# Second attention of a gated two-layer block: ScalarE's wait for the read-back moved from the first to the fourth copy, and the first copy placed directly behind the last exponential

## The chip, the cores and the metric

The kernel runs on one core of a Trainium2 chip. The metric is the device time of one execution in microseconds (us). Each of the core's engines takes its instructions strictly from its own list: TensorE (PE; its weight loads are shown apart as PEld), VectorE (DVE), ScalarE (ACT), GpSimd (POOL) and SyncE (SP, which here only issues DMA transfers). Engines meet through semaphores: an instruction can wait until a counter has reached a value, and what stands behind it on the same engine waits as well.

## The reference, cut to what matters

The network applies to `x` (64 rows of a batch, 128 positions, width 128) an attention by feature maps, a mixture of experts, a second attention with relative positions, and a second mixture of experts. Each is added to `x` times the tanh of a gate. The change lies in the second attention, whose queries come from the normalized `x` and whose keys and values come from a context of 77 positions:

```
q, k, v = (x_norm @ Wq + bq), (ctx @ Wk + bk), (ctx @ Wv + bv)      # split into 16 heads of width 8
scores  = einsum('bhqd,bhkd->bhqk', q, k) + einsum('bhqd,qkd->bhqk', q, rel_key_table[ids])
attn    = softmax(scores / sqrt(8))
out     = einsum('bhqk,bhkd->bhqd', attn, v) + einsum('bhqk,qkd->bhqd', attn, rel_value_table[ids])
x       = x + tanh(g_xattn[1]) * (out @ Wo + bo)
```

The last term of `out` are the relative values: each query position has its own table of 77 value vectors.

## The kernel before, in words

The second attention handles one batch row n at a time, in slots: slot n issues pieces of rows n-4 to n+4 on each engine, in an order that is written out by hand in one function `slot` per engine. Slots -4 to 3 and 60 to 67 are unrolled; slots 4 to 59 are a loop of two slots per turn. Tiles have two buffers, chosen by the parity p of the row. Nothing reorders an engine's list.

A row's scores are made in four quarters u (four groups of eight query positions each). For each quarter TensorE forms the scores (`scores`, L1557 and L1559, 20 matmuls), VectorE takes the row maximum (`row_max`, L1864) and subtracts it (`subtract_max`, L1871), ScalarE takes the exponential (`exp`, L1699), TensorE turns it (`turn`, L1568), ScalarE and VectorE write its high and low half in 16 bits (`high_prob`, L1706, and `low_prob`, L1878), and TensorE multiplies by the value tables (`relative`, L1579, 12 matmuls). The product is in one PSUM bank, `a_rel`, for every quarter in turn, so ScalarE copies it out (`copy_relative`, L1718, into `a_rel_all`) before TensorE may write the next quarter.

When all four quarters are copied, SyncE writes `a_rel_all` to DRAM in eight transfers (`write_relative`, L1498; semaphore `r_out`) and reads it back in another layout (`read_relative`, L1504; semaphore `r_in`), and GpSimd adds it to the other half of the output (`add_relative`, L1778). The DRAM buffer and `a_rel_all` also have two copies by parity. So row n may overwrite `a_rel_all` only when the writes of row n-2 are done (`r_out`), and its writes may overwrite DRAM only when the read of row n-2 is done (`r_in`). SyncE waits for the fourth copy before it issues a row's writes, and ScalarE's waits stand ahead of a copy, so that either copy can carry the wait for `r_in`.

For a later row, n+3 in slot n, ScalarE applies the normalization (`normalize`, L1693, for row n+4), TensorE turns it (`prep_turn`, L1522), ScalarE copies the high half (`copy_xn`, L1667, tile `a_xt_high`) and VectorE subtracts it to get the low half (`low_xn`, L1837, tile `a_xt_low`). `low_xn(n+3)` stands in VectorE's list behind `subtract_max(n, 3)`, `low_prob(n, 0)`, `low_prob(n, 1)` and a residual addition, and ahead of all of the maxima and subtractions of row n+1 but none of row n.

On TensorE, the pieces around the change stand in this order: `scores(n+1, 0)`, the output projection of row n-3, `scores(n+1, 1)`, `relative(n, 0)`, two turns. `scores(n+1, 1)` writes the PSUM bank that `subtract_max(n, 3)` reads, so it waits for that subtraction (semaphore `shifted`), as `exp(n, 3)` does on ScalarE. In the last lines of ScalarE's slot, `exp(n, 3)` is followed by `normalize`, `copy_xn` and `copy_relative(n, 0)`, and the next slot begins with `high_prob(n, 2)`.

Of the kernel before, what the change touches and what calls it, by code (L numbers as in the profile page):

```python
# [53 lines left out]
def wait(eng, sem, value):  # L54

    if isinstance(value, int) and value <= 0:
        return
    eng.wait_ge(sem, value)  # L58


def inside(n, lo, hi):

    return lo <= n < hi if isinstance(n, int) else True


def slots(eng, first, lo, hi, last, body):

    for n in range(first, lo):
        body(n, n % 2)
    if hi > lo:  # L70
        with eng.Fori(0, (hi - lo) // 2) as i:
            for r in range(2):
                body(2 * i + (lo + r), (lo + r) % 2)
    for n in range(max(lo, hi), last):
        body(n, n % 2)
# [1308 lines left out]
def relative_attention(nc, B, io, x_all, stats, mean, rstd, xn_shift, ident, gates, ctx_t, tables, q_dram, r_dram):  # L1384
# [6 lines left out]
    with ExitStack() as ctx:  # L1391
# [80 lines left out]
        with nc.Block(name="a1") as block:  # L1472
# [184 lines left out]
            @block.scalar  # L1657
            def _(act):
                act.wait_ge(weights_in, 16 * len(WEIGHTS))
                act.wait_ge(weights_ready, 1)  # L1660
                nc.scalar.activation(w_out[0][:, :], w_o[:, :], ACT.Copy).then_inc(w_out_high, 1)

                def copy_xn(n, p):
                    if inside(n, 0, B):
                        act.wait_ge(xn_t, n + 1)
                        wait(act, proj_ready, n - 1)
                        nc.scalar.activation(xt[p][0][:, :], prep_ps[:, 0:P], ACT.Copy).then_inc(xt_high, 1)  # L1667

                def high_parts(n, p):
                    o = 1 - p  # L1670
                    if inside(n, -2, B):
                        act.wait_ge(proj_ready, n + 3)
                        if inside(n + 1, 0, B):
                            wait(act, score_ready, 4 * n)
                            last = nc.scalar.activation(k_t[o][0][:, :], prep_ps[:, K_COLS], ACT.Identity,
                                                        bias=b_k[:, 0:1])
                        if inside(n, 0, B):
                            wait(act, mix_ready, n - 1)
                            last = nc.scalar.activation(value[p][:, :, 0:HD],
                                                        prep_ps[0:KC, V_COLS].rearrange("k (h d) -> k h d", d=HD),  # L1680
                                                        ACT.Copy)
                        if inside(n + 2, 0, B):
                            wait(act, q_out[p], (n + 2 - p) * 8)
                            nc.scalar.activation(q_parts[p][:, 0, :], prep_ps[:, ROW_COLS], ACT.Copy)
                            wait(act, q_head_ready, 2 * n + 2)
                            last = nc.scalar.activation(q_t[p][0][:, :], prep_ps[:, Q_COLS], ACT.Identity,
                                                        bias=b_q[:, 0:1])
                        last.then_inc(proj_high, 1)

                def normalize(n, p):  # L1690
                    if inside(n, 0, B):
                        wait(act, xn_t, n - 1)
                        nc.scalar.activation(xn[p][:, :], x_all[:, n, :], ACT.Identity, bias=xn_shift[:, n, :],  # L1693
                                             scale=rstd[:, n, :]).then_inc(xn_ready, 1)

                def exp(n, u):
                    if inside(n, 0, B):
                        act.wait_ge(shifted, 4 * n + u + 1)
                        nc.scalar.activation(prob[u][:, :, :], prob[u][:, :, :], ACT.Exp, scale=SCALE).then_inc(exped, 1)  # L1699

                def high_prob(n, p, u):
                    if inside(n, 0, B):
                        act.wait_ge(prob_ready, 4 * n + u + 1)
                        wait(act, rel_ready, 4 * n + u - 7)
                        wait(act, mix_ready, n - 1)
                        nc.scalar.activation(prob_t[p][0][:, 4 * u:4 * u + 4, :],  # L1706
                                             trans_ps[u % 2][0:KC, :].rearrange("k (g r) -> k g r", g=4),
                                             ACT.Copy).then_inc(prob_high, 1)

                def copy_relative(n, p, u):  # L1710
                    if inside(n, 0, B):
                        act.wait_ge(rel_ready, 4 * n + u + 1)
                        if u == 0:
                            wait(act, r_out[p], (n - p) * QC * 8)
                            wait(act, r_in[p], (n - p) * 8)
                        if u == 3:
                            wait(act, mixed_ready, n - 1)
                        nc.scalar.activation(rel_all[p][:, 4 * u:4 * u + 4, :].rearrange("r g w -> r (g w)"),  # L1718
                                             rel_ps[:, 0:4 * QC * HD], ACT.Copy).then_inc(rel_copied, 1)

                def copy_rows(n):
                    if inside(n, 0, B):
                        act.wait_ge(mix_ready, n + 1)
                        wait(act, rows_turned, n)
                        nc.scalar.activation(mixed_rows[:, :, :].rearrange("r u q -> r (u q)"), rows_ps[:, :],
                                             ACT.Copy).then_inc(rows_copied, 1)

                def high_mixed(n, p):
                    if inside(n, 0, B):
                        act.wait_ge(mixed_turned, n + 1)  # L1730
                        wait(act, y_ready, n - 1)
                        nc.scalar.activation(mixed_t[p][0][:, :], fin_ps[:, 0:P], ACT.Copy).then_inc(mixed_high, 1)

                def slot(n, p):
                    o = 1 - p
                    high_prob(n - 1, o, 2)
                    exp(n, 0)
                    high_prob(n - 1, o, 3)
                    copy_relative(n - 1, o, 1)
                    exp(n, 1)  # L1740
                    high_parts(n, p)
                    copy_relative(n - 1, o, 2)
                    high_prob(n, p, 0)
                    high_mixed(n - 3, o)
                    exp(n, 2)
                    high_prob(n, p, 1)
                    copy_relative(n - 1, o, 3)
                    copy_rows(n - 1)
                    exp(n, 3)
                    normalize(n + 4, p)  # L1750
                    copy_xn(n + 3, o)
                    copy_relative(n, p, 0)

                slots(act, FIRST, LO, HI, LAST, slot)

            @block.gpsimd
# [315 lines left out]
```

## Time and profile before

| what | us |
|---|---|
| median of 3 runs (lowest, highest) | 2190.94 (2188.76, 2191.07) |
| the profiled execution | 2186.11 |
| its span, first to last instruction | 2184.2 |
| first and last copy of relative values in the span | 1228.7, 1772.0 |

Over the whole span TensorE shows 93% busy, VectorE 87%, ScalarE and GpSimd 72% each. Those shares are means over six stages that have different limits; the second attention is to be read by itself. The time of a slot is read best from an instruction that occurs once per slot, such as `low_xn` on VectorE, from one start to the next. A row of a timeline gives start and duration in us, and in brackets how long the engine sat idle before it and what ended that idle time. Starts and ends of consecutive instructions on ScalarE and VectorE overlap a little, and ends of matmuls are modelled.

### The profile page before, as it was taken

The page shows a single profiled execution, that of the slowest core. Times are in us where ns is not written, and L with a number is a line of the kernel's source. Part 1 is how long each engine was busy: PE and PEld are TensorE (multiplying, and loading weights), DVE is VectorE, ACT ScalarE, POOL GpSimd, SP SyncE. Part 2 cuts the span into 40 slices and gives each one's busy share as a digit, 9 for nine tenths or more (in the row PEclk, how much of TensorE's full clock was granted, in tenths as well). Part 3 has the DMA queues.
Part 4 walks back from the last instruction along what each step waited for, and adds up shares of the span by engine and source line. Part 5 has one row for each costly group of instructions (what it writes and reads, how often), then busy time and mean ns, then how long its engine had stood idle before and what let it go on. Part 6 is the DMA issues. An engine that isn't in the chain of part 4 may idle for free. (4 is left out here: it accounts for less than half of the span.)

```text
span 2184.2 us, 82970 instructions
## 1 busy us (share of the span) xinstructions
PE 2035.4 (93%) x28380; PEld 1568.6 (72%) x28380; DVE 1904.4 (87%) x4327; ACT 1570.4 (72%) x3516; POOL 1575.8 (72%) x1457
## 2 busy tenths in 40 slices
PE   3999999977999999999998799999999966999999
PEld 2788888854666666666665689999999944666666
DVE  5899999987888888888888689999999968888888
ACT  3788888875565655555555578888888756888887
POOL 1576777743666666666665789999999933888887
PEclk9999999987999999999999799999999978999999
DMA  5000000002432222222220455555555520000000
GB/s 155 14 6 7 6 7 6 7 2 74 102 90 82 78 86 82 82 85 83 79 84 16 85 81 89 82 89 82 89 83 89 83 60 1 15 10 14 10 14 15
DMA packets 476443, 121.41 MB, mean 56 GB/s; under 512 B 431879, under 2 KB 446855, under 8 KB 475604
## 3 DMA queue, kind: packets, MB, share of 16 engines
q1 hardware_dynamic: 476084, 120.41, 25.2%
q8 instruction: 42, 0.69, 0.1%
q14 instruction: 29, 0.24, 0.0%
q10 hardware_dynamic: 288, 0.07, 0.0%
HBM read 106.51 MB, written 13.89 MB: 55 GB/s over the span
## 5 line engine op out<-in xcount | busy, mean ns | idle before, releaser
L1220 POOL TENSOR_TENSOR f_low<-f_hidden,f_high 128x512 f16<-128x512 f32 x336 | 442.4, 1322 | 217.9 <-ACT f_high L1152 216.0
L1178 DVE TENSOR_TENSOR f_hidden<-f_hidden,f_share 128x512 f32<-128x512 f32 x336 | 374.2, 1114 | 0.0
L1367 POOL TENSOR_TENSOR f_low<-f_hidden,f_high 128x512 f16<-128x512 f32 x256 | 296.7, 1160 | 74.1 <-ACT f_high L1310 74.1
L1158 ACT ACTIVATE f_act_out<-f_gate 128x512 f32<-128x512 f32 x336 | 200.5, 597 | 193.2 <-PE f_gate L1122 193.1
L1201 DVE SCALAR_TENSOR_TENSOR f_hidden<-f_up,f_act_out 128x512 f32<-128x512 f32 x336 | 229.8, 684 | 83.2 <-PE f_up L1122 51.0
L1152 ACT ACTIVATE f_high<-f_hidden 128x512 f16<-128x512 f32 x336 | 210.5, 626 | 72.9 <-DVE f_hidden L1178 71.6
L1132 PE MATMUL f_y<-w_high,f_high 128*128 128x128 f16 x1344 | 243.3, 219 | 2.0 <-POOL f_low L1220 2.0
L1769 POOL TENSOR_TENSOR a_q_head_high<-a_q_t_high,a_head_mask 128x2048 f16<-128x2048 f16 x64 | 233.0, 3641 | 16.3 <-DVE a_q_t_low L1847 8.0
L1132 PE MATMUL f_y<-w_high,f_low 128*128 128x128 f16 x1344 | 243.4, 219 | 0.0
L1132 PE MATMUL f_y<-w_low,f_high 128*128 128x128 f16 x1344 | 243.3, 219 | 0.0
L1769 POOL TENSOR_TENSOR a_q_head_low<-a_q_t_low,a_head_mask 128x2048 f16<-128x2048 f16 x64 | 233.0, 3641 | 0.0
L1353 DVE SCALAR_TENSOR_TENSOR f_hidden<-f_in,f_act_out 128x512 f32<-128x512 f32 x256 | 175.8, 687 | 49.7 <-ACT f_act_out L1317 49.7
L1317 ACT ACTIVATE f_act_out<-f_in 128x512 f32<-128x512 f32 x256 | 152.9, 597 | 65.4 <-PE f_in L1279 59.6
L1557 PE MATMUL a_score<-a_k_t_high,a_q_head_high 128*128 128x77 f16 x1024 | 186.4, 201 | 4.8 <-POOL a_q_head_low L1769 2.8
L1291 PE MATMUL f_y<-w_high,f_high 128*128 128x128 f16 x1024 | 184.8, 219 | 2.3 <-DVE x_all L1331 0.6
L1559 PE MATMUL a_score<-table_low,a_q_pos 128*128 128x77 f16 x1024 | 186.7, 202 | 0.0
L1559 PE MATMUL a_score<-table_high,a_q_pos 128*128 128x77 f16 x1024 | 186.6, 202 | 0.0
L1557 PE MATMUL a_score<-a_k_t_high,a_q_head_low 128*128 128x77 f16 x1024 | 186.4, 201 | 0.0
L1557 PE MATMUL a_score<-a_k_t_low,a_q_head_high 128*128 128x77 f16 x1024 | 186.2, 201 | 0.0
L1291 PE MATMUL f_y<-w_high,f_low 128*128 128x128 f16 x1024 | 184.6, 219 | 0.0
L1291 PE MATMUL f_y<-w_low,f_high 128*128 128x128 f16 x1024 | 184.6, 219 | 0.0
L1878 DVE TENSOR_TENSOR a_prob_t_low<-a_trans,a_prob_t_high 77x512 f16<-77x512 f32 x256 | 166.6, 670 | 15.1 <-ACT a_prob_t_high L1706 14.3
(280 smaller groups left out, 8171.1 us busy)
## 6 DMA issues: line engine op xcount, KB each, us to landing
f_share<-expert_shares SPq DMA_DIRECT2D x128, 256.0 KB, 3.1
a_q_pos<-queries SPq DMA_DIRECT2D x64, 512.0 KB
f_share<-expert_shares SPq DMA_DIRECT2D x128, 128.0 KB, 3.0
relative_values<-a_rel_all SPq DMA_DIRECT2D x512, 8.0 KB
x_all<-in_x SPq DMA_DIRECT2D x4, 1024.0 KB, 8.0
f_share<-expert_shares SPq DMA_DIRECT2D x128, 32.0 KB, 1.8
queries<-a_q_parts SPq DMA_DIRECT2D x64, 64.0 KB, 3.1
a_rel<-relative_values SPq DMA_DIRECT2D x64, 64.0 KB, 2.1
```

The lines of the kernel that those rows point to most:

```text
L1132: mm = nc.tensor.matmul(dst, h[r][:, own], w_down[part][:, m, :], start=(m == 0 and t == 0 and k == 0), stop=(m == M - 1 and k == 2), skip ...
L1152: nc.scalar.activation(high[r][:, :], hidden[r][:, :], ACT.Copy).then_inc(high_ready, 1)
L1158: nc.scalar.activation(act_out[m % RING][:, :], gate_ps[m % BANKS][:, :], ACT.Silu, scale=1.0 / WSCALE).then_inc(act_ready, 1)
L1178: nc.vector.tensor_tensor(hidden[r][:, :], hidden[r][:, :], share[k][:, :, :].rearrange("p t q -> p (t q)"), ALU.mult).then_inc(scaled, 1)
L1201: nc.vector.scalar_tensor_tensor(out=hidden[r][:, :], in0=up_ps[m % BANKS][:, :], scalar=1.0 / WSCALE, in1=act_out[r][:, :], op0=ALU.mult, ...
L1220: nc.gpsimd.tensor_tensor(low[r][:, :], hidden[r][:, :], high[r][:, :], ALU.subtract).then_inc(low_ready, 1)
L1291: mm = nc.tensor.matmul(dst, h[m % RING][:, own], w_down[part][:, m, :], start=(c == 0 and t == 0 and k == 0), stop=(c == per - 1 and k == 2),
L1353: nc.vector.scalar_tensor_tensor(out=dst, in0=src, scalar=scalar, in1=a, op0=op, op1=ALU.mult).then_inc(hidden_ready, 1)
L1367: nc.gpsimd.tensor_tensor(low[k][:, :], hidden[k][:, :], high[k][:, :], ALU.subtract).then_inc(low_ready, 1)
L1557: nc.tensor.matmul(dst, q[:, QC * g:QC * (g + 1), :], t[:, :], start=(k == 0), stop=False)
L1559: mm = nc.tensor.matmul(dst, q_pos[p][:, g, :], key_table[k][:, 0, window], start=False, stop=(k == 1))
L1769: nc.gpsimd.tensor_tensor(q_head[p][k][:, :, :], q_t[p][k][:, :].unsqueeze(2).broadcast_to([P, P, NH]), head_mask[:, :].unsqueeze(1).broad ...
```

## The change

The wait for `r_in` goes from quarter 0 to quarter 3 in `copy_relative`, and in ScalarE's slot `copy_relative(n, p, 0)` goes ahead of `normalize` and `copy_xn`:

```diff
                         if u == 0:
                             wait(act, r_out[p], (n - p) * QC * 8)
+                        if u == 3:
                             wait(act, r_in[p], (n - p) * 8)
-                        if u == 3:
                             wait(act, mixed_ready, n - 1)
...
                     exp(n, 3)
+                    copy_relative(n, p, 0)
                     normalize(n + 4, p)
                     copy_xn(n + 3, o)
-                    copy_relative(n, p, 0)
```

The lists of the other four engines stay as they are, word for word. On ScalarE, in the second slot of the loop's turn, the fourth copy (with `a1_mixed_ready`) and the end of the slot read so; `a1_rel_ready` is raised by `relative` on TensorE, `a1_shifted` by `subtract_max`, `a1_xn_t` by `prep_turn`:

```order
-L1718 ACTIVATE a_rel_all<-a_rel 128x256 [waits a1_mixed_ready,a1_rel_ready]
+L1718 ACTIVATE a_rel_all<-a_rel 128x256 [waits a1_mixed_ready,a1_r_in0,a1_rel_ready]
 L1725 ACTIVATE a_mixed_rows<-a_rows 128x512 [waits a1_rows_turned,a1_mix_ready]
 L1698 REGISTER_ALU
 L1699 ACTIVATE a_prob<-a_prob 128x308 [waits a1_shifted]
+L1718 ACTIVATE a_rel_all<-a_rel 128x256 [waits a1_r_out1,a1_rel_ready]
 L1693 ISA [waits a1_xn_t]
 L1693 REGISTER_ALU
 L1693 ACTIVATE a_xn<-x_all,xn_shift,rstd 128x128
 L1667 ACTIVATE a_xt_high<-a_prep 128x128 [waits a1_proj_ready,a1_xn_t]
-L1718 ACTIVATE a_rel_all<-a_rel 128x256 [waits a1_r_in1,a1_r_out1,a1_rel_ready]
 L71 REGISTER_ALU
```

The copy with its wait for `a1_rel_ready` has moved ahead of three instructions of `normalize` and ahead of `copy_xn`. In the first slot of the turn the same happens, there with the wait for `a1_rel_ready` as an instruction of its own (L58) directly ahead of the copy:

```order
 L1699 ACTIVATE a_prob<-a_prob 128x308 [waits a1_shifted]
+L58 ISA [waits a1_rel_ready]
+L1718 ACTIVATE a_rel_all<-a_rel 128x256 [waits a1_r_out0]
 L1693 ISA [waits a1_xn_t]
 L1693 REGISTER_ALU
 L1693 ACTIVATE a_xn<-x_all,xn_shift,rstd 128x128
 L1667 ACTIVATE a_xt_high<-a_prep 128x128 [waits a1_proj_ready,a1_xn_t]
-L58 ISA [waits a1_rel_ready]
-L1718 ACTIVATE a_rel_all<-a_rel 128x256 [waits a1_r_in0,a1_r_out0]
```

Here too the wait and the copy stand ahead of what feeds VectorE's `low_xn`, instead of behind it.

## Rows read from the trace of the kernel before

**Rows 1.** Busy time by stretch: PE, PEld, DVE, ACT, POOL, granted clock, DMA share, GB/s
```profile
1246.00:1285.00 39.00, 33.46 (x786) 31.21 (x787) 30.25 (x84) 28.20 (x80) 31.73 (x16) 1.00 0.49 77
1402.00:1477.00 75.00, 74.62 (x1779) 71.56 (x1775) 70.22 (x197) 62.66 (x180) 72.36 (x37) 1.00 0.55 86
```

**Rows 2.** Waits, 1300 to 1700 us: waiter, releaser, total us, times, longest
```profile
ACT a_rel_all L1718 <- DMA a_rel<-relative_values: 37.7, 46, 1.4
ACT a_prob L1699 <- DVE a_prob L1871: 17.4, 52, 0.5
DVE a_xt_low L1837 <- ACT a_xt_high L1667: 15.1, 48, 0.3
...
ACT a_prob_t_high L1706 <- issue: 4.4, 21, 0.2
...
PE a_rel L1579 <- ACT a_rel_all L1718: 0.7, 3, 0.2
```

**Rows 3.** Timeline of ScalarE, end of one slot: start, duration, instruction, idle before
```profile
1408.55 0.37 ACT L1718 ACTIVATE a_rel_all<-a_rel 128x256 f32<-128x256 f32 x1
1408.82 0.59 ACT L1725 ACTIVATE a_mixed_rows<-a_rows 128x512 f32<-128x512 f32 x1
1409.30 0.46 ACT L1699 ACTIVATE a_prob<-a_prob 128x308 f32<-128x308 f32 x1
1409.64 0.49 ACT L1693 ACTIVATE a_xn<-x_all,xn_shift,rstd 128x128 f32 x1
1410.03 0.27 ACT L1667 ACTIVATE a_xt_high<-a_prep 128x128 f16<-128x128 f32 x1
1410.92 0.39 ACT L1718 ACTIVATE a_rel_all<-a_rel 128x256 f32<-128x256 f32 x1 [0.62 <-DMA a_rel<-relative_values]
1411.51 0.59 ACT L1706 ACTIVATE a_prob_t_high<-a_trans 77x512 f16<-77x512 f32 x1 [0.20 <-issue]
```

**Rows 4.** Timeline of VectorE, the fourth subtraction and `low_xn` of three slots
```profile
1408.18 0.46 DVE L1871 TENSOR_TENSOR a_prob<-a_score,a_top 128x308 f32<-128x308 f32 x1
...
1410.33 0.29 DVE L1837 TENSOR_TENSOR a_xt_low<-a_prep,a_xt_high 128x128 f16<-128x128 f32 x1 [0.30 <-ACT a_xt_high L1667]
...
1416.46 0.47 DVE L1871 TENSOR_TENSOR a_prob<-a_score,a_top 128x308 f32<-128x308 f32 x1
...
1418.63 0.29 DVE L1837 TENSOR_TENSOR a_xt_low<-a_prep,a_xt_high 128x128 f16<-128x128 f32 x1 [0.31 <-ACT a_xt_high L1667]
...
1424.63 0.46 DVE L1871 TENSOR_TENSOR a_prob<-a_score,a_top 128x308 f32<-128x308 f32 x1
...
1426.93 0.29 DVE L1837 TENSOR_TENSOR a_xt_low<-a_prep,a_xt_high 128x128 f16<-128x128 f32 x1 [0.33 <-ACT a_xt_high L1667]
```

**Rows 5.** Timeline of TensorE: first matmul of the second scores, first of the relative values
```profile
1409.39 0.20 PE L1557 MATMUL a_score<-a_k_t_high,a_q_head_high 128*128 128x77 f16 x1
...
1410.09 0.20 PE L1579 MATMUL a_rel<-table_high,a_prob_t_high 77*128 77x64 f16 x1
```

**Rows 6.** Timeline: a first copy that waited for TensorE, with the first matmul it needs
```profile
1401.78 0.20 PE L1579 MATMUL a_rel<-table_high,a_prob_t_high 77*128 77x64 f16 x1
...
1402.47 0.38 ACT L1718 ACTIVATE a_rel_all<-a_rel 128x256 f32<-128x256 f32 x1 [0.33 <-PE a_rel L1579]
```

**Rows 7.** Timeline of the last slots: TensorE set free by VectorE
```profile
1767.93 0.69 DVE L1878 TENSOR_TENSOR a_prob_t_low<-a_trans,a_prob_t_high 77x512 f16<-77x512 f32 x1 [2.14 <-ACT a_prob_t_high L1706]
...
1768.79 0.21 PE L1579 MATMUL a_rel<-table_high,a_prob_t_high 77*128 77x64 f16 x1 [0.72 <-ACT a_rel_all L1718]
```

**Rows 8.** Timeline of VectorE: `low_xn` of slots 0, 6 and 60
```profile
1228.52 0.27 DVE L1837 TENSOR_TENSOR a_xt_low<-a_prep,a_xt_high 128x128 f16<-128x128 f32 x1
...
1284.82 0.29 DVE L1837 TENSOR_TENSOR a_xt_low<-a_prep,a_xt_high 128x128 f16<-128x128 f32 x1 [0.30 <-ACT a_xt_high L1667]
...
1738.13 0.28 DVE L1837 TENSOR_TENSOR a_xt_low<-a_prep,a_xt_high 128x128 f16<-128x128 f32 x1
```

**Rows 9.** DMA issues on the page: instruction, count, KB each, median us to landing
```profile
a_rel<-relative_values SPq DMA_DIRECT2D x64, 64.0 KB, 2.1
```

## The prediction, made before the changed kernel was run

> **What bounds the kernel now.** I read the busy shares of the second attention first, then the list of waits, then the timelines of the three engines that meet around the moved copy. In a settled stretch of 75 us TensorE is 99% busy, VectorE 94%, GpSimd 96%, and TensorE's clock is granted in full [rows 1]; so the reader is to see a stage with almost no slack anywhere, in which a wait that is put on a loop shows at once. A slot takes (1738.13 - 1284.82) / 54 = 8.39 us on average between the `low_xn` of slots 6 and 60 [rows 8]; undisturbed ones take 8.30 us [rows 4].
>
> The list of waits names the largest stall of the stage: ScalarE's first copy waits 37.7 us in 400 us for the read of relative values [rows 2]. But nearly nobody waits for that copy: TensorE loses 0.7 us to it, in 3 of 48 slots [rows 2]. The wait that does recur in every slot is another one: VectorE's `low_xn` waits for ScalarE's `copy_xn`, 48 times in 48 slots, 15.1 us in all, and ScalarE's exponentials wait for VectorE's subtractions, 17.4 us [rows 2]. Those two are a ring: subtraction on VectorE, exponentials and copies on ScalarE, `copy_xn`, `low_xn`, then in VectorE's order the maxima and subtractions of the next row. The stall of 37.7 us stands behind `copy_xn` in ScalarE's list, outside the ring: in the slot shown `copy_xn` starts at 1410.03 and the waiting copy at 1410.92 [rows 3].
>
> **The change part by part.** *The moved wait.* It adds and removes no instruction of work and issues no transfer. At quarter 3 the read it waits for has long landed: 2.1 us after its issue [rows 9], which is about when the first copy ran before, and the fourth copy comes nearly a slot later. SyncE's writes wait for that fourth copy as before. What goes is a stall of 37.7 / 48 = 0.8 us per slot behind `copy_xn`; what is late next there is the first copy's other condition, the product `relative(n, 0)` on TensorE. Worth by itself: at most what disturbed slots cost, 8.39 - 8.30 = 0.09 us per slot, 5 us over 54 slots; at least nothing.
>
> *The moved copy.* It brings a wait for TensorE ahead of `normalize` and `copy_xn`, and so into the ring. Queued behind it on ScalarE are these two and then `high_prob(n, 2)`; who waits for them is `low_xn`, at once, since it waits in every slot already. How long the wait is follows from one event. `exp(n, 3)` and TensorE's `scores(n+1, 1)` are both set free by the same subtraction, `subtract_max(n, 3)`. ScalarE needs a third of a microsecond for its exponential (1409.30 to the next start at 1409.64 [rows 3]); TensorE has to do 20 score matmuls and then the 12 of `relative(n, 0)`. The way from the end of that subtraction to the start of `low_xn` is now:
>
> VectorE's end to TensorE's first matmul, 0.17 us (1767.93 + 0.69 = 1768.62 to 1768.79 [rows 7]); the 20 score matmuls, 1410.09 - 1409.39 = 0.70 us [rows 5]; first matmul of the relative values to the copy that waits for them, 1402.47 - 1401.78 = 0.69 us [rows 6]; copy to next start, 1408.82 - 1408.55 = 0.27 us; `normalize` to `copy_xn`, 1410.03 - 1409.64 = 0.39 us [rows 3]; `copy_xn` to `low_xn`, 1410.33 - 1410.03 = 0.30 us [rows 3, 4]. Sum 2.52 us.
>
> Before, the same way took 1410.33 - 1408.64 = 1.69 us in one slot and 1418.63 - 1416.93 = 1.70 us in the next [rows 4]. The rest of the ring is VectorE's own list from `low_xn` to the end of the next fourth subtraction, 1416.93 - 1410.33 = 6.60 us and 1425.09 - 1418.63 = 6.46 us [rows 4], mean 6.53 us, in which it hardly waits for anyone. So the ring becomes 2.52 + 6.53 = 9.05 us.
>
> To that comes a gap in ScalarE's instruction stream that the trace shows behind a copy that had to wait: `high_prob` starts 0.20 us late for "issue" [rows 3], 4.4 us in 48 slots [rows 2], 0.09 us per slot. Now the address instructions of `normalize` stand behind such a copy. I take the 0.09 us: 9.14 us per slot. The bounds: below, no time between VectorE and TensorE and no gap, 9.05 - 0.17 = 8.88 us; above, the full distance of a waiting copy to its next instruction, 1411.51 - 1410.92 = 0.59 us in place of 0.27 [rows 3], 9.37 us. All the others have room in 9.14 us: TensorE's pieces fit in 8.3 us, GpSimd's in 0.96 x 8.39 = 8.1 us.
>
> *The sum.* Slots 6 to 60: 54 x (9.14 - 8.39) = 54 x 0.75 = +40 us. The first six slots take 56.3 us before, 9.38 each [rows 8], since SyncE's transfers are late there; at 9.14 each they would gain 1.4 us, and the first slot gives back about 1 us, copy to `low_xn` (0.27 + 0.39 + 0.30): nothing. The last slots, which have no `copy_xn`, keep SyncE's pace; the first of them loses a stall of at most the 2.1 us of a landing [rows 9]: -2 us. Together +38 us. On the profiled execution, 2186.1 us, that is 2224 us; the median of the runs shown is 4.8 us above it, and the forecast for the median is 2191 + 38 = 2229 us. With the bounds: 54 x (8.88 - 8.39) - 2 = +24, and 54 x (9.37 - 8.39) = +53: 2215 to 2244 us, the forecast's own range.
>
> **The rivals.** *Only the copy's own time comes into the ring.* If TensorE's product were ready when the exponential is issued, the ring would grow by 0.27 us: 8.30 + 0.27 = 8.57 us, 54 x 0.18 = +10 us, less 2: 2199 us. For it: TensorE starts `scores(n+1, 1)` late today, 1409.39 against 1408.64 + 0.17 = 1408.81 [rows 4, 5], so 0.58 us could come back when others slow down; that is in my sum. Against it: the copy could follow the exponential at 1409.64, and the product in the trace allows it at 1410.09 + 0.69 = 1410.78; 1.14 us would have to come back, and the score matmuls cannot start before the subtraction. Chance 0.06.
>
> *Faster: the read no longer paces the ring.* VectorE has about 0.06 x 8.39 = 0.5 us idle per slot [rows 1]; if the lengthened way from subtraction to `low_xn` (2.52 against 1.70) fell into it, the stalls for the read would be gone, slots would all run at 8.30 us, 54 x 0.09 = -5 us, and the last slots give another 2: 2184 us. It decides only if VectorE can wait 0.82 us longer at `low_xn` and lose less than 0.09. Against it: 0.3 us of the idle half microsecond is the very wait at `low_xn` [rows 4]. Chance 0.05.
>
> *No change: TensorE paces the stage and hides it.* TensorE waits for almost nothing [rows 2] and has those 0.58 us of released work in hand. If its own work sets the slot, a longer way on ScalarE shows nowhere: 2191 us. The Trainium skill (Perfetto Trace Analysis, Identifying the Most-Contended Engine) says the engine with the highest occupancy is the one whose gain counts, with the share of weight loads as TensorE's measure; by it TensorE rules here and ScalarE's order is free. This trace agrees on the share (71.56 of 75 us, 95% [rows 1]), not on the conclusion, since a ring needs no busy engine. Against it from the rows: 0.82 us more on the ring exceeds the 0.58 us in hand, and the rest falls on TensorE each slot. Chance 0.05.
>
> **How the numbers follow.** Forecast 0.84, and the rivals 0.06, 0.05 and 0.05. Slower by over 0.2% (about what can be told from no change) takes the forecast and the first rival: 0.90; within it 0.05; faster 0.05. The range begins at 2204 us, between the first rival and the forecast's lower end, and ends at 2246 us, just over its upper end; left out are the rivals and what the bounds miss.
>
> **What would show it.** Right: `low_xn` to `low_xn` at 9.0 to 9.3 us in slots 10 to 58; `low_xn`'s wait up from 0.3 to some 1.1 us, on 55 slots or more; the first copy waiting about 1.1 us for TensorE's relative values and not for the read; the fourth copy without a wait for the read; new waits of TensorE for the subtractions, and its busy share down to about 92%. The granted clock should stay full: with 86% busy it was [rows 1]. Wrong: slots at 8.3 to 8.4 us, or a first copy that starts with hardly any idle time; then the product is earlier than I have it, or the ring has slack that the waits don't show.

## The result, and the profile after

| | before | after |
|---|---|---|
| median of 4 runs each (lowest, highest), us | 2189.85 (2187.84, 2191.07) | 2220.73 (2218.61, 2222.93) |
| the profiled execution, us | 2186.11 | 2222.93 |
| its span, us | 2184.2 | 2221.0 |

The change makes the kernel slower: ratio 1.0142 [1.0129, 1.0154], +30.9 us by the medians. The two profiled executions lie 36.8 us apart, since that of before lies 1.7 us under the shortest of its four runs, and that of after is the longest of its four.

Start with the pace: `low_xn` of slots 0, 6 and 60 on VectorE, from the timeline of after (start and duration in us, instruction, in brackets idle time before it and what ended it). They answer to [rows 8].

```profile
1231.63 0.29 DVE L1837 TENSOR_TENSOR a_xt_low<-a_prep,a_xt_high 128x128 f16<-128x128 f32 x1 [1.09 <-ACT a_xt_high L1667]
...
1290.27 0.29 DVE L1837 TENSOR_TENSOR a_xt_low<-a_prep,a_xt_high 128x128 f16<-128x128 f32 x1 [1.52 <-ACT a_xt_high L1667]
...
1775.17 0.29 DVE L1837 TENSOR_TENSOR a_xt_low<-a_prep,a_xt_high 128x128 f16<-128x128 f32 x1 [0.67 <-ACT a_xt_high L1667]
```

Slots 6 to 60 take (1775.17 - 1290.27) / 54 = 8.98 us each, against 8.39: +31.6 us in 54 slots. Slots 0 to 6 take 58.64 us against 56.30, +2.3; the start of the stage to slot 0 takes 1.2 us more, and the stage's end behind slot 60 takes 1.0 us less. The sum inside the stage is +34.1 us; the other stages together make the remaining 2.7 us between the two profiled executions.

The longest waits of after from 1300 to 1700 us (waiter, releaser, us in total, times, longest) answer to [rows 2]:

```profile
ACT a_prob L1699 <- DVE a_prob L1871: 76.7, 134, 0.9
DVE a_xt_low L1837 <- ACT a_xt_high L1667: 47.2, 44, 1.1
POOL a_q_head_high L1769 <- DVE a_value L1855: 37.4, 44, 0.9
ACT a_rel_all L1718 <- PE a_rel L1579: 17.1, 44, 0.4
PE a_trans L1568 <- DVE a_prob_t_low L1878: 10.9, 45, 0.3
```

In this stretch no copy waits for the read of relative values any more; that wait was 37.7 us. In its place `low_xn` waits 1.1 us in every slot instead of 0.3, the first copy waits 0.4 us for TensorE's product in every slot, and GpSimd, TensorE and the exponentials all wait for VectorE. The new order on ScalarE, from its timeline in after, answers to [rows 3]:

```profile
1404.78 0.59 ACT L1725 ACTIVATE a_mixed_rows<-a_rows 128x512 f32<-128x512 f32 x1
1405.26 0.46 ACT L1699 ACTIVATE a_prob<-a_prob 128x308 f32<-128x308 f32 x1
1406.08 0.38 ACT L1718 ACTIVATE a_rel_all<-a_rel 128x256 f32<-128x256 f32 x1 [0.36 <-PE a_rel L1579]
1406.36 0.48 ACT L1693 ACTIVATE a_xn<-x_all,xn_shift,rstd 128x128 f32 x1
1406.75 0.26 ACT L1667 ACTIVATE a_xt_high<-a_prep 128x128 f16<-128x128 f32 x1
1406.98 0.59 ACT L1706 ACTIVATE a_prob_t_high<-a_trans 77x512 f16<-77x512 f32 x1
```

The reader is to see that the copy starts 0.82 us after the exponential, where `normalize` used to start 0.34 us after it, and that `copy_xn` comes 0.67 us after the copy. The two ends of that stretch on VectorE, fourth subtractions and `low_xn` of two slots, answer to [rows 4]:

```profile
1404.14 0.47 DVE L1871 TENSOR_TENSOR a_prob<-a_score,a_top 128x308 f32<-128x308 f32 x1
1407.05 0.29 DVE L1837 TENSOR_TENSOR a_xt_low<-a_prep,a_xt_high 128x128 f16<-128x128 f32 x1 [1.05 <-ACT a_xt_high L1667]
...
1413.16 0.46 DVE L1871 TENSOR_TENSOR a_prob<-a_score,a_top 128x308 f32<-128x308 f32 x1
1416.11 0.29 DVE L1837 TENSOR_TENSOR a_xt_low<-a_prep,a_xt_high 128x128 f16<-128x128 f32 x1 [1.09 <-ACT a_xt_high L1667]
```

From the subtraction's end to `low_xn` it is 2.44 us in the first slot and 2.49 us in the second, 2.46 on average; before it was 1.70. From `low_xn` to the end of the next fourth subtraction it is 1413.62 - 1407.05 = 6.57 us (6.47 in the slots between), as before. The first slot's new distance, 2.91 us between the two starts, contains one thing that the old had not: TensorE. Its first score matmul and its first matmul of the relative values in after answer to [rows 5]:

```profile
1404.83 0.20 PE L1557 MATMUL a_score<-a_k_t_high,a_q_head_high 128*128 128x77 f16 x1
...
1405.53 0.20 PE L1579 MATMUL a_rel<-table_high,a_prob_t_high 77*128 77x64 f16 x1
```

The copy follows the second of these by 0.55 us (0.63 in the next slot, 1414.51 to 1415.14).

The busy times by stretch (PE, PEld, DVE, ACT, POOL, granted clock, DMA share, GB/s) answer to [rows 1]:

```profile
1246.00:1285.00 39.00, 35.20 (x743) 32.66 (x744) 28.61 (x79) 26.17 (x77) 30.53 (x16) 0.96 0.44 69
1402.00:1477.00 75.00, 73.06 (x1684) 68.36 (x1681) 64.99 (x187) 57.58 (x168) 66.75 (x34) 1.00 0.51 78
```

All engines do less per us in the settled stretch: VectorE 87% instead of 94%, GpSimd 89% instead of 96%. TensorE still reads 97%; its matmul count tells more, 1684 instead of 1779.

### The profile page after: what moved, and what is told of

It reads as the page before. It is cut to its first block and busy times, and to the rows that moved or that the text cites. A ratio compares the mean times of both kernels' runs of the same rounds, so it can differ in the third digit from the quotient of the medians.

```text
span 2221.0 us, 82970 instructions
## 1 busy us (share of the span) xinstructions
PE 2059.8 (93%) x28380; PEld 1579.7 (71%) x28380; DVE 1898.9 (85%) x4327; ACT 1564.2 (70%) x3516; POOL 1575.3 (71%) x1457
## 5 line engine op out<-in xcount | busy, mean ns | idle before, releaser
L1699 ACT ACTIVATE a_prob<-a_prob 128x308 f32<-128x308 f32 x256 | 117.8, 460 | 109.3 <-DVE a_prob L1871 109.3
```

## The experiments

The measure throughout is the slot (mean `low_xn` to `low_xn` over slots 6 to 60 of a trace) and the way (end of the fourth subtraction to `low_xn`, mean over the same slots). In after they are 8.98 and 2.46 us, in before 8.39 and 1.72. Runs of before on the four chips used had medians from 2191.87 to 2199.53 us, so each ratio is to runs of before on the same chip.

| kernel | us | before, us | ratio, 95% interval | slot, us | way, us |
|---|---|---|---|---|---|
| wait moved alone | 2194.03 | 2195.21 | 0.9995 [0.9986, 1.0004] | 8.52 | 1.94 |
| copy moved alone | 2228.84 | 2195.21 | 1.0148 [1.0132, 1.0163] | 9.11 | 2.59 |
| copy between `normalize` and `copy_xn` | 2199.69 | 2195.21 | 1.0019 [1.0009, 1.0028] | 8.62 | 2.12 |
| extra copy that waits for nobody | 2193.54 | 2195.21 | 0.9992 [0.9983, 1.0001] | 8.52 | 2.00 |
| half of the transfers | 2171.93 | 2199.53 | 0.9865 [0.9846, 0.9883] | 8.29 | 1.77 |
| half of the transfers, extra copy | 2182.31 | 2199.53 | 0.9922 [0.9906, 0.9938] | 8.51 | 1.98 |
| after, TensorE's product first | 2207.31 | 2192.32 | 1.0064 [1.0049, 1.0079] | 8.74 | 2.22 |
| SyncE reads the queries first | 2316.41 | 2199.53 | 1.0527 [1.0512, 1.0542] | 10.56 | 3.37 |
| ScalarE reads the queries, early | 2329.46 | 2192.32 | 1.0628 [1.0613, 1.0642] | 10.80 | 4.23 |
| the same, `copy_xn` first | 2309.76 | 2192.32 | 1.0536 [1.0522, 1.0550] | 10.43 | 3.84 |
| ScalarE reads the queries, late | 2174.35 | 2191.87 | 0.9915 [0.9899, 0.9930] | 8.29 | 1.68 |

Theory: the moved copy brings TensorE's product into the ring of ScalarE and VectorE. Rivals: the copy's own time does it, or the moved wait does.

**The two parts apart.** The wait alone, with the copy in its old place:

```diff
                         if u == 0:
                             wait(act, r_out[p], (n - p) * QC * 8)
-                            wait(act, r_in[p], (n - p) * 8)
                         if u == 3:
+                            wait(act, r_in[p], (n - p) * 8)
```

> Only the wait for the read is moved to the fourth copy; the copies keep their old places. My theory (the cost is the moved copy, which brings a wait for TensorE's product into the ring of ScalarE and VectorE): the ring is as before, the first copy no longer waits for the read, slots run at 8.30 to 8.36 us instead of 8.39; 2182 to 2190 us, about 2186. Rival (the moved wait itself costs, by holding the fourth copy and SyncE's writes behind it): most of the 31 us appear here, over 2210 us, and the fourth copy waits for the read.

The copy alone, with both waits still at quarter 0:

```diff
                     exp(n, 3)
+                    copy_relative(n, p, 0)
                     normalize(n + 4, p)
                     copy_xn(n + 3, o)
-                    copy_relative(n, p, 0)
```

> Only the copy is moved behind the last exponential; the wait for the read stays at the first copy. My theory: in the changed kernel the read is issued at 1412.61 and lands 2.1 us later, before the first copy could start at 1415.14 anyway, so settled slots stay at 8.98 us; some early slots lose up to 2 us each more: 2220 to 2232 us. Rival (the moved wait costs): about 2190 us. Rival (the read's landing rules once it is in the ring): slots of 9.3 us and more, over 2240 us.

The copy alone gives the whole loss: 1.0148 against 1.0142, a difference inside the intervals. Its slots are 9.11 us and not the 8.98 expected, since the copy, now in the ring, also waits for the read in 19 of the 44 slots of these 400 us. Its longest relevant waits, 1300 to 1700 us, show both releasers of the copy, now inside the ring:

```profile
DVE a_xt_low L1837 <- ACT a_xt_high L1667: 52.4, 44, 1.6
...
ACT a_rel_all L1718 <- DMA a_rel<-relative_values: 11.1, 19, 1.0
...
ACT a_rel_all L1718 <- PE a_rel L1579: 10.8, 25, 0.5
```

The wait alone gives nothing, though it removes the largest stall of before and a gain of some us had been expected. What is late in its place is SyncE. Its timeline with the wait moved (SPq is SyncE's list of issues; L1504 is the read of relative values, L1498 their writes, L1492 the queries' read, L1485 the queries' write):

```profile
1403.87 0.34 SPq L1504 DMA_DIRECT2D a_rel<-relative_values  x1
1404.35 2.49 SPq L1498 DMA_DIRECT2D relative_values<-a_rel_all  x4
1407.06 0.42 SPq L1492 DMA_DIRECT2D a_q_pos<-queries  x1
1407.53 3.44 SPq L1498 DMA_DIRECT2D relative_values<-a_rel_all  x4
1411.09 0.53 SPq L1485 DMA_DIRECT2D queries<-a_q_parts  x1
1412.31 0.34 SPq L1504 DMA_DIRECT2D a_rel<-relative_values  x1
1412.79 2.50 SPq L1498 DMA_DIRECT2D relative_values<-a_rel_all  x4
```

One turn of this list takes 1412.31 - 1403.87 = 8.44 us without a wait for any engine: the fourth copy starts at 1411.18 and SyncE comes to its writes only at 1412.79. SyncE's waits in the whole 400 us:

```profile
SPq L1504 <- DMA relative_values<-a_rel_all: 23.8, 47, 0.8
SPq L1498 <- ACT a_rel_all L1718: 7.4, 12, 2.0
```

The first row is SyncE's wait for its own last write to land before it may read the row back, 0.5 us a turn; it is part of the turn's 8.44 us. The second row must not be read as waits for a fourth copy: all 12 stand at the first write behind the queries' read, and that write waits for a count that the four writes ahead of it had already seen. The first write of a row follows the read by 0.13 to 0.14 us in all 47 turns of these 400 us, so SyncE is held up by no engine at all. It is SyncE that holds up others: GpSimd's `add_relative` waits for the read 37 times, 16.9 us in all. How this reaches the ring was not followed further.

The same rows were to be had from the trace of before, where SyncE's turn from one read to the next was already 1417.08 - 1408.69 = 8.39 us, the very pace of the slots:

```profile
1408.69 0.34 SPq L1504 DMA_DIRECT2D a_rel<-relative_values  x1
1409.16 2.56 SPq L1498 DMA_DIRECT2D relative_values<-a_rel_all  x4
1411.87 0.51 SPq L1492 DMA_DIRECT2D a_q_pos<-queries  x1
1412.42 3.32 SPq L1498 DMA_DIRECT2D relative_values<-a_rel_all  x4
1415.85 0.53 SPq L1485 DMA_DIRECT2D queries<-a_q_parts  x1
1417.08 0.33 SPq L1504 DMA_DIRECT2D a_rel<-relative_values  x1
```

The list of SyncE's waits in before, 1300 to 1700 us, seems to say otherwise:

```profile
SPq L1498 <- ACT a_rel_all L1718: 35.6, 49, 1.1
```

But 47 of these 49 are again the write behind the queries' read, whose issue is slow by itself: it takes 1.38 us on average where the other writes take 0.61. The first write of a row waits for the fourth copy in 2 of 47 turns, 0.5 us in all.

**The copy's own time, without its wait.** Two kernels with the wait moved: the first copy between `normalize` and `copy_xn`, and the first copy in its old place with an idle copy of the same size, from a tile of zeros, behind the last exponential.

```diff
                     normalize(n + 4, p)
+                    copy_relative(n, p, 0)
                     copy_xn(n + 3, o)
-                    copy_relative(n, p, 0)
```

> As the changed kernel, but with the first copy between normalize and copy_xn. My theory: the start of the copy is set by TensorE's product as before, normalize runs in the time in which ScalarE waited, and the way from subtraction to low_xn gets shorter by normalize's 0.39 us: slots of 8.6 us, 54 x 0.38 = 21 us less, 2200 us (2195 to 2206). Rival (what costs is one more copy's time ahead of low_xn, not the wait): no change from the changed kernel, 2221 us.

```diff
+                def idle_copy(n):
+                    if inside(n, 0, B):
+                        nc.scalar.activation(idle_to[:, :], idle_from[:, :], ACT.Copy)
...
                     exp(n, 3)
+                    idle_copy(n)
                     normalize(n + 4, p)
```

> Order of the kernel before with the wait moved, and one more copy of the same shape (128x256, from a tile of zeros in SBUF to another that nobody reads) directly behind the last exponential, where the first copy was put, but with no wait at all. My theory: only its own time comes into the ring, 0.27 to 0.36 us: slots of 8.6 us, 2198 to 2206 us, low_xn waiting 0.6 us per slot; the other two thirds of the changed kernel's loss are the wait for TensorE. Rival (the copy's time is the loss): 2221 us. Rival (the ring has slack): as the moved wait alone, 2186 us.

The first came as expected, at 8.62 us per slot. The idle copy cost nothing against the wait moved alone (8.52 us per slot both; 2193.54 us, where 2198 to 2206 had been expected). The reason offered was SyncE's list, which takes as long as the ring with the idle copy. The next kernels test it by making that list short.

**SyncE's list made short.** From row 2 on, each half issues two of its four transfers, and the waits for the writes count four per row instead of eight; the idle copy then stands on top of that. A run of the unchanged kernel on the same chip gives the comparison.

```diff
-                        for c in range(QC // 2 * half, QC // 2 * (half + 1)):
+                        some = QC // 2 if isinstance(n, int) and n < 2 else QC // 4
+                        for c in range(QC // 2 * half, QC // 2 * half + some):
```

> The kernel before, unchanged, for a trace from the same chip as the next three, to read its slots against theirs. My theory (before, the pace comes from SyncE's queue and the read-back, not from the ring): slots of 8.4 to 8.6 us, in which SyncE's writes follow its own read directly. Rival (the ring paces it): 8.3 us.

> As the moved wait alone, but from row 2 on only four of the eight transfers that write the relative values are issued, so that half of them are old; the output is not the reference's. It takes some 2.5 us per slot out of SyncE's queue. My theory (with the moved wait alone, SyncE's queue is what paces a slot at 8.5 us): slots fall to the floor of the ring and TensorE, 8.23 to 8.32 us, 54 x 0.2 = 11 us less than the moved wait alone, 2176 to 2188 us. Rival (ring or TensorE pace it already): no change.

```diff
                     exp(n, 3)
+                    idle_copy(n)
```

> As half_writes (half of the relative values are old), with the extra copy without a wait behind the last exponential. My theory: without SyncE's queue as the pace, the extra copy's 0.3 us shows in the ring: slots of 8.51 us as in the run of the extra copy with all transfers, 10 to 16 us above half_writes. Rival (a copy's own time there costs nothing): the same as half_writes.

The unchanged kernel had 8.56 us per slot on this chip, against 8.39 on the first, and a row's first write follows SyncE's read by 0.13 to 0.23 us in all 47 turns, as expected. With half of the transfers slots take 8.29 us, and now the idle copy costs 0.22 us a slot, 10.4 us in all. The slots and the price came as expected; the time with half of the transfers is 4 us below its range. Much of that lies in the last slots: from `low_xn` of slot 60 to the end of the stage it takes 37.9 us, with the wait moved alone 47.4. The longest waits with half of the transfers show that SyncE no longer paces, since it waits for others in every slot (in the second row 48 waits, 45.4 us, stand at a row's first write; nearly all of the rest is the slow write behind the queries' read), and GpSimd's wait for the read is gone:

```profile
SPq L1485 <- DVE a_q_parts L1846: 82.9, 48, 2.1
SPq L1499 <- ACT a_rel_all L1719: 58.1, 97, 1.1
```

**TensorE's product earlier.** In after, `relative(n, 0)` is put ahead of `scores(n+1, 1)` in TensorE's list, so that the copy need not wait for the 20 score matmuls.

```diff
-                    scores(n, p, 1)
                     relative(n - 1, o, 0)
+                    scores(n, p, 1)
```

> As the changed kernel, with TensorE's relative(n, 0) ahead of scores(n+1, 1) instead of behind. The product then waits for low_prob(n, 0), which ends 0.56 us after the fourth subtraction, instead of for 0.70 us of score matmuls. My theory (TensorE's product sets when the moved copy runs): the way from subtraction to low_xn gets 0.14 us shorter, slots of 8.83 to 8.86 us, 7 to 8 us less than the changed kernel, a ratio to before of about 1.010. Rival (the wait is for something else, the loop's order on ScalarE alone): unchanged, 1.014.

(The lines show that list's slot n, which is one ahead of the names used here.) By the ratios, 1.0064 instead of 1.0142, more than half of the loss goes, and more than expected: 8.74 us per slot instead of 8.98. The copy's wait for the product has nearly gone, and TensorE now waits for VectorE's low half of the probabilities. Waits of this kernel, 1300 to 1700 us:

```profile
PEld a_rel L1579 <- DVE a_prob_t_low L1878: 20.1, 46, 0.5
...
PE a_rel L1579 <- DVE a_prob_t_low L1878: 12.2, 46, 0.3
...
ACT a_rel_all L1718 <- PE a_rel L1579: 4.2, 23, 0.2
```

**SyncE relieved of the queries' read.** If SyncE's list paces the kernel with the wait moved, moving one read out of its way should bring slots to 8.3 us. The first three attempts missed. SyncE itself issues the read of the queries ahead of that of the relative values:

```diff
                 def slot(n, p):
                     o = 1 - p
+                    read_queries(n + 2, p)
                     read_relative(n - 2, p)
                     write_relative(n - 1, o, 0)
-                    read_queries(n + 2, p)
```

> As the moved wait alone, with another order in SyncE's slot: the read of the queries goes ahead of the read of relative values, into the time in which SyncE waits for its writes to land (about 0.7 us), instead of between the two halves of the writes. All transfers stay. My theory (SyncE's queue paces): its loop gets 0.4 to 0.5 us shorter, slots fall to 8.3 us, 8 to 12 us less than before. Rival (the read of relative values then lands later behind 512 KB of queries, and GpSimd's addition waits for it): no gain, or up to 20 us more, with GpSimd waiting over 1 us per slot.

Or ScalarE issues it, ahead of its third exponential, and in a second kernel with `copy_xn` also ahead of `normalize`:

```diff
 # SyncE
-                    read_queries(n + 2, p)
...
 # ScalarE
                     high_mixed(n - 3, o)
+                    read_queries(n + 2, p)
                     exp(n, 2)
```

> As the moved wait alone, but the read of the queries (one transfer per slot, 0.4 to 0.5 us of issue) is issued by ScalarE, behind its copy for the output projection and ahead of the third exponential, where it has 0.3 us idle, instead of by SyncE between the two halves of its writes. All transfers stay, the output is the reference's. My theory (with the moved wait, SyncE's queue paces the slots): its loop gets 0.5 to 1 us shorter, slots fall to the ring's 8.3 us plus up to 0.2 us for the issue on ScalarE: 0.3 to 0.9% less than before. Rival (the transfers' own time on the DMA engines paces, not their issue): no change.

```diff
                     exp(n, 3)
-                    normalize(n + 4, p)
                     copy_xn(n + 3, o)
+                    normalize(n + 4, p)
```

> As act_reads, and copy_xn goes ahead of normalize, directly behind the last exponential, so that the way from the fourth subtraction to low_xn gets normalize's 0.39 us shorter: the opposite of the change. My theory: the ring falls to about 7.9 us, TensorE's own 8.2 to 8.3 us pace the slots, and the issue on ScalarE is covered: 0.5 to 1.2% less than before. Rival (the issue on ScalarE costs elsewhere): as before or more.

All three lost 5 to 6%, for a reason that neither side had named: the read of the queries must wait until SyncE's write of the same queries, issued directly before, has landed. SyncE's waits in the first of them:

```profile
SPq L58 <- DMA queries<-a_q_parts: 91.9, 38, 2.7
```

On ScalarE, SyncE's issue of the write and ScalarE's of the read, in the timeline of the second kernel (lines there are 7 lower than in before behind SyncE's part):

```profile
1399.98 0.36 SPq L1485 DMA_DIRECT2D queries<-a_q_parts  x1
```

```profile
1403.06 0.37 ACTq L1718 DMA_DIRECT2D a_q_pos<-queries  x1
```

3.1 us lie between, and the third exponential stands behind them. So these runs said nothing about SyncE's list. The last run puts the same read where the write has landed, at the end of ScalarE's slot, with the wait moved and the first copy in its old place:

```diff
 # ScalarE, the read taken from SyncE as above
                     normalize(n + 4, p)
                     copy_xn(n + 3, o)
                     copy_relative(n, p, 0)
+                    read_queries(n + 2, p)
```

> The wait for the read moved to the fourth copy, the first copy in its old place, and the read of the queries taken from SyncE's list and issued by ScalarE as the last instruction of its slot, directly behind the first copy. In the trace of the kernel before, SyncE issues that read at 1400.98 and 1409.60, between the second and third writes of relative values; ScalarE's slot ends near 1411, and the queries' write issued at 1405.12 lands 3.0 us later, at 1408.1, so ScalarE should not wait here as it did (3.1 us a slot) when the read stood ahead of its third exponential. Theory (SyncE's own queue paced the kernel with the moved wait at 8.5 us a slot, the ring of ScalarE and VectorE alone 8.29): SyncE loses 0.5 to 0.6 us of issue per slot, slots come down to 8.3 to 8.4 us, 54 x 0.12 to 0.25 = -6 to -13 us, ratio 0.994 to 0.997. Rival (SyncE's queue is not what paces; the transfers' own time is): slots stay at 8.5, ratio 0.999 to 1.001. Third case (the write of the queries has still not landed, or the reader of the queries, TensorE or GpSimd, gets them too late): a wait of 0.5 us or more a slot on ScalarE for the queries, ratio above 1.005.

It comes out at 0.9915, faster than before and after, and a little better than its range: slots take 8.29 us as with half of the transfers, though all eight are issued. SyncE's timeline in this kernel (L1492 is now the writes, L1498 the read of relative values):

```profile
1402.94 0.34 SPq L1498 DMA_DIRECT2D a_rel<-relative_values  x1
1404.00 5.10 SPq L1492 DMA_DIRECT2D relative_values<-a_rel_all  x8
1410.17 0.37 SPq L1485 DMA_DIRECT2D queries<-a_q_parts  x1
1410.95 0.50 SPq L1498 DMA_DIRECT2D a_rel<-relative_values  x1
```

Its waits, 1300 to 1700 us, show that it waits for other engines twice in each slot, 78.4 us in all; the list has room again:

```profile
SPq L1492 <- ACT a_rel_all L1711: 39.9, 48, 0.9
SPq L1485 <- DVE a_q_parts L1845: 38.5, 48, 1.0
```

TensorE then shows no idle time. Its row by stretch, columns as above:

```profile
1300.00:1700.00 400.00, 400.00 (x9590) 385.74 (x9588) 376.53 (x1062) 334.92 (x967) 388.55 (x193) 1.00 0.56 88
```

## Why the prediction was right, point by point

**The mechanism** held: the direction, the engines and the place are those forecast. The slot less the way, which is VectorE's own list from `low_xn` on, stays the same: 8.98 - 2.46 in after, 8.74 - 2.22 with the product first, 8.29 - 1.77 with half of the transfers and 8.52 - 2.00 with the idle copy, all 6.52 us, and 8.51 - 1.98 = 6.53 with both. That is the prediction's 6.53 [rows 4]. In these kernels what is added on the way is added to the slot.

**The way** was put at 2.52 us and is 2.46. Its terms in after's two slots: end of the subtraction to the first matmul 0.22 and 0.19 us (0.17 [rows 7]); score matmuls 0.70 (0.70); first matmul of the product to the copy 0.55 and 0.63 (0.69 [rows 6]); the other three 0.97 (0.96). The mis-sized term is the third, the product to the copy, 0.10 us too long: it was read from one copy of before and measured 0.08 us of spread in after.

**The gap of 0.09 us** behind a waiting copy did not appear: copy to `normalize` is 0.28 us, as without a wait. So the slot is 8.98 and not 9.14 us, 54 x 0.16 = 8.6 us less than the sum had; the bound of 8.88 was nearer than the value taken.

**The early slots** were to give nothing and cost 3.5 us. SyncE's transfers stay late there, and the moved copy suffers from it, as ScalarE's copies in after show, below one of TensorE's waits for the queries' read:

```profile
1257.20 0.20 PE L1557 MATMUL a_score<-a_k_t_high,a_q_head_high 128*128 128x77 f16 x1 [2.06 <-DMA a_q_pos<-queries]
...
1260.68 0.38 ACT L1718 ACTIVATE a_rel_all<-a_rel 128x256 f32<-128x256 f32 x1 [4.00 <-PE a_rel L1579]
...
1279.56 0.38 ACT L1718 ACTIVATE a_rel_all<-a_rel 128x256 f32<-128x256 f32 x1 [1.47 <-DMA relative_values<-a_rel_all]
```

The second copy waits for the writes of row n-2, the condition that stayed at quarter 0; the forecast had taken those slots as paced by SyncE alone.

**The sum and the number.** Against the profiled execution of before the sum was +38 us, and the two profiled executions differ by 36.8: errors of -8.6 in the slots, +3.5 early, +1.0 at the end and +2.7 in other stages nearly cancel, by luck. Of the 8.3 us between 2229 and 2220.73, 7.0 come from the last step: before's profiled execution lay 4.8 us under its median, and that was added; after's lies 2.2 us above.

**The check list.** `low_xn` at 9.0 to 9.3 us: 8.91 and 9.07 by turns, at the edge. Its wait of 1.1 us, and a fourth copy that does not wait for the read: right. The first copy's wait of 1.1 us: 0.36 to 0.41. That entry contradicted the sum: it took TensorE's product where it stood in before, while the sum had already let TensorE start 0.58 us earlier. TensorE at 92%: it reads 97%, and its matmuls of 1300 to 1700 us fell by 6.4%, from 9465 to 8860; the busy time of modelled matmuls hides short waits. The new waits of TensorE are mostly for VectorE's low half of the probabilities (10.9 us in 45 times) and seldom for the subtractions, as that list tells (2.5 us in 14 times). The clock is full in the settled stretch, but 0.96 from 1246 to 1285 us, the mean of 2.4 GHz and of one stretch of 3.4 us at 1.2 GHz, from 1257.7 us on, which began just after TensorE's wait of 2.06 us shown above.

**The rivals.** *The copy's own time* is real, 0.22 us on the ring, but only where SyncE's list is short; against the floor of 8.29 us after's 0.69 us are 0.22 of it and 0.47 of waiting for TensorE's product. *Faster* was wrong, and so was the reason given for the moved wait's worth: the read's stall had no 5 us behind it, because SyncE's list, with its wait for its own writes, takes 8.4 us by itself. *TensorE hides it* was wrong for after. The prediction took the Trainium skill (Perfetto Trace Analysis, Identifying the Most-Contended Engine) to name TensorE. By the shares that this section names, weight loads for TensorE and busy time for the other engines, GpSimd was slightly ahead: 72.36 against 71.56 of 75 us before [rows 1]. Neither set the pace there, since SyncE's list took 0.1 us a slot more than the 8.29 us of the kernels in which it was made short. In those TensorE may set it: it shows no idle time, and an undisturbed way of 1.70 us [rows 4] with VectorE's 6.52 would make 8.22. But matmul ends are modelled, and no run separated TensorE from the ring there.

What stays open: the same kernel's slots take 8.39 us on one chip and 8.56 on another. SyncE's turns differ alike (8.40 and 8.58 us on average from 1300 to 1700 us), and by one issue, the write behind the queries' read (1.38 and 1.58 us); why that takes longer on one chip is not known. Nor is how much of the last kernel's gain its early slots bring (52.4 us for slots 0 to 6, against 56.3 and 60.0 in two traces of before). The read moved to ScalarE without moving the wait was not tried.

## What to carry to other kernels

When an instruction that waits is moved ahead of work that another engine waits for, follow one event from its release through every engine to that waiter and add the whole way; busy shares and the size of the removed stall told nothing of it here. Before crediting a removed stall, add up the issuing queue's own list from one turn to the next, with its wait for its own transfers: if that equals the period and the queue waits for no engine, the stall only shows where the queue's pace surfaces. A list of waits can credit a slow issue to an engine; look at which instruction stands there. A read-back belongs behind other work, at least the landing time after its write.

## What the runs showed of the hardware that was not expected

- The issue that stands directly behind the 512 KB read of the queries in the same queue takes longer, in both kinds seen there: an 8 KB write 1.38 us on average in before, where the other writes take 0.61, and the read of relative values 1.49 us, against 0.34 in before, where SyncE reads the queries first. With the queries' read in ScalarE's queue, issued in the midst of the eight writes (1405.75 us), each of them takes 0.54 to 0.62 us at the same DMA share (0.56, in before 0.55). So the slowing goes with the shared queue and not with the traffic.
- That slow issue differs from chip to chip: 1.38 us in before and 1.39 in after, 1.45 on the chip of the kernel with TensorE's product first, 1.49 to 1.52 on that of the first four experiments, 1.54 to 1.58 on that of the halved transfers. The medians of before on these four chips rank alike: 2189.85, 2192.32, 2195.21 and 2199.53 us.
- A 64 KB write in small pieces lands 3.0 to 3.2 us after its issue. A read-back placed closer held SyncE's queue for 2.4 us a slot (91.9 us in 38 slots), and ScalarE, where it issued it, for 2.9 and 3.0 us a slot with the issue.
- From 1300 to 1700 us the clock was granted in full in all kernels but the three that waited for that landing: 0.94, 0.96 and 0.98 on average, a mixture of 2.4 and 1.2 GHz. In these three TensorE stood still for up to 1.9 us at a time, in the others for 0.6 us at most.
